# An earlier start of the second attention's first two score tiles, and another order in the feed-forward part

## The edit

Score tiles 0 and 1 of the second attention, with copy, maximum and shift, and the exponential of tile 0, move ahead of `attention(1)` on their engines. The transposed `x` of unit 1 moves with them. GpSimd does both shifts ahead of its eighth weight split, and its list in the feed-forward part is reordered; so is VectorE's. Nothing is computed more or less often.

```diff
-        XT_AT = (..., {1: 2 * UNITS + 1, 4: 2 * UNITS + 2, 8: 2 * UNITS + 3, 12: 2 * UNITS + 4})
+        XT_AT = (..., {1: 2 * UNITS + 2, 5: 2 * UNITS + 3, 12: 2 * UNITS + 4})
...
         def score_bank(i, s):
-            return BANK[2 + (s + i) % 2]
+            return BANK[4] if (i, s) == (1, 1) else BANK[2 + (s + i) % 2]
 # GpSimd
-            for u in range(UNITS):
+            for u in range(2):
                 spread(KB, 0, u)
-                if u >= 2:
-                    inverse_std(UNITS + u + 2)
                 spread(VB, 1, u)
-                if u == 0:
-                    inverse_std(UNITS + 1)
-                split_low(1 + 2 * u)
-                if u == 1:
-                    inverse_std(UNITS + 2)
-                split_low(2 + 2 * u)
-                if u == 1:
-                    inverse_std(UNITS + 3)
+            split_low(1)
+            inverse_std(UNITS + 1)
+            split_low(2)
+            spread(KB, 0, 2)
+            spread(VB, 1, 2)
+            inverse_std(UNITS + 2)
+            split_low(3)
+            inverse_std(UNITS + 3)
+            split_low(4)
+            spread(KB, 0, 3)
+            spread(VB, 1, 3)
+            inverse_std(UNITS + 4)
+            split_low(5)
+            split_low(6)
+            inverse_std(UNITS + 5)
+            split_low(7)
+            shift(1, 0)
+            shift(1, 1)
+            split_low(8)
             attention(1)
 # ScalarE
+                        if i == 1 and t == 0:
+                            act_e.wait_ge(raw_split, 1 + LOADS)
...
             ffn_tail(UNITS - 1, 0)
+            early_scores_out(0)
+            transposed_high(2 * UNITS + 1)
+            early_scores_out(1)
+            exponential(1, 0)
             ffn_tail(UNITS - 1, 1)
             attention(1)
 # VectorE
-            relu_low(CH0)
-            ffn_tail(0, 0)
             top_two(0, 2)
             top_two(0, 3)
             norm_aggregate(UNITS + 1)
             norm_variance(UNITS + 1)
+            relu_low(CH0)
+            ffn_tail(0, 0)
             relu_low(CH0 + 1)
             transposed_low(UNITS + 2)
             norm_stats(UNITS + 2)
+            norm_aggregate(UNITS + 2)
+            norm_variance(UNITS + 2)
             top_two(1, 0)
             relu_low(CH0 + 2)
             top_two(1, 1)
             ffn_tail(0, 2)
-            norm_aggregate(UNITS + 2)
-            norm_variance(UNITS + 2)
             relu_low(CH0 + 3)
             top_two(1, 2)
             top_two(1, 3)
+            ffn_tail(1, 0)
...
                         if u == UNITS - 1:
                             ffn_tail(u, 0)
+                            largest(1, 0)
+                            transposed_low(2 * UNITS + 1)
+                            largest(1, 1)
                         top_two(u, 2)
 # TensorE
                 if c == 1 and u == UNITS - 1:
                     pe.wait_ge(mask_done, 1)
-                    pe.wait_ge(h0_lo, g + 1)
                     scores(1, 0)
+                if c == 2 and u == UNITS - 1:
+                    transpose_x(2 * UNITS + 1)
+                    scores(1, 1)
...
-                if s == 1:
+                if s == VW_AT:
                     transpose_back(UNITS - 1)
-                if s == VW_AT:
                     make_vw1(UNITS - 1)
```

More of the change, by code:

```diff
@@ L252, in flamingo_kernel @@
         AGGR_AT = ({0: 1, 1: 2, 3: 3}, {3: 2 * UNITS + 2, 5: 2 * UNITS + 3, 9: 2 * UNITS + 4})
-        XT_AT = ({0: 1, 2: 2, 4: 3, 7: 4}, {1: 2 * UNITS + 1, 4: 2 * UNITS + 2, 8: 2 * UNITS + 3, 12: 2 * UNITS + 4})
+        XT_AT = ({0: 1, 2: 2, 4: 3, 7: 4}, {1: 2 * UNITS + 2, 5: 2 * UNITS + 3, 12: 2 * UNITS + 4})
         TAIL_GLT, TAIL_GLT_SB, TAIL_GL, TAIL_EXP, TAIL_WT = 15, 16, 16, 17, 18
@@ L264, in flamingo_kernel @@
         VW_AT = 2
+        EARLY = 2
         def score_bank(i, s):
-            return BANK[2 + (s + i) % 2]
+            return BANK[4] if (i, s) == (1, 1) else BANK[2 + (s + i) % 2]
         SPLIT_AT = {4: 0, 5: 1, 6: 2, 8: 3}
@@ L412, in split_low, with shift @@
                                         ewh[:, c, :].bitcast(f32), ALU.subtract).then_inc(raw_split, 1)
+            def shift(i, s):
+                pool.wait_ge(s_max[i], s + 1)
+                v = heads_of(SC[s % 6], LANES)
+                nc.gpsimd.tensor_tensor(v, v, smax[:, s % 6, :, None].to_broadcast([ROWS, LANES, KEYS]),
+                                        ALU.subtract).then_inc(s_sub[i], 1)
             def attention(i):
@@ L421, in attention @@
                                                 ALU.mult).then_inc(p_norm[i], 1)
[L422 to L426, removed]
+                    if s < STEPS[i] and (i == 0 or s >= EARLY):
+                        shift(i, s)
                     if s in AGGR_AT[i]:
@@ L555, in gate_logits_out, with exponential, early_scores_out @@
                 nc.scalar.activation(glT, bank[0:EXPERTS, :], ACT.Copy).then_inc(glT_sb, 1)
+            def exponential(i, t):
+                u, k = divmod(t, PER_UNIT)
+                if i == 1 and k == 0:
+                    act_e.wait_ge(ln_inv, 2 * UNITS + u + 1)
+                act_e.wait_ge(s_sub[i], t + 1)
+                if i == 0:
+                    last = nc.scalar.activation(SC[t % 6], SC[t % 6], ACT.Exp)
+                else:
+                    last = nc.scalar.activation(SC[t % 6], SC[t % 6], ACT.Exp, scale=rs[:, 2 * UNITS + u, k:k + 1])
+                last.then_inc(p_exp[i], 1)
+            def early_scores_out(s):
+                act_e.wait_ge(s_ps[1], s + 1)
+                nc.scalar.activation(SC[s], score_bank(1, s)[:], ACT.Copy).then_inc(s_sb[1], 1)
             def attention(i):
                 for s in range(STEPS[i] + LAG_PT):
-                    if s < STEPS[i]:
+                    if s < STEPS[i] and (i == 0 or s >= EARLY):
                         u = s // UNIT_STEPS[i]
@@ L581, in attention @@
                     t = s - LAG_EXP
[L582 to L591, removed]
+                    if 0 <= t < STEPS[i] and (i, t) != (1, 0):
+                        exponential(i, t)
                     if i == 1 and s == STEPS[1] + LAG_PT - 1:
@@ L871, in transposed_low, with largest @@
                                         ALU.subtract).then_inc(xt_lo, 1)
+            def largest(i, s):
+                dve.wait_ge(s_sb[i], s + 1)
+                if i == 1 and s < 6:
+                    dve.wait_ge(p_norm[0], STEPS[0])
+                nc.vector.reduce_max(smax[:, s % 6, :], heads_of(SC[s % 6], LANES), AX.X).then_inc(s_max[i], 1)
             def attention(i):
                 for s in range(STEPS[i] + LAG_RES):
[L875 to L880, removed]
+                    if s < STEPS[i] and (i == 0 or s >= EARLY):
+                        largest(i, s)
                     if s in AGGR_AT[i]:
@@ L1050, in _ @@
                     if c == 0:
-                        ffn_tail(u - 1, 0)
+                        if u > 2:
+                            ffn_tail(u - 1, 0)
                         norm_aggregate(UNITS + u + 2)
@@ L1227, in attention @@
                 for s in range(STEPS[i] + LAG_AV):
-                    if s < STEPS[i] and (i, s) != (1, 0):
+                    if s < STEPS[i] and (i == 0 or s >= EARLY):
                         scores(i, s)
```

## What the kernel has to compute

```python
x = x + tanh(g_xattn[0]) * attention(layernorm(x), ctx)   # 8 heads, 32 keys
x = x + tanh(g_ffn[0]) * ffn(layernorm(x))                # 128 -> 512 -> 128, relu, top 2 gates
x = x + tanh(g_xattn[1]) * attention(layernorm(x), ctx)   # 16 heads, 32 keys
x = x + tanh(g_ffn[1]) * experts(layernorm(x))            # 8 routed experts, top 4, and a shared one
```

## Baseline

| | us |
|---|---|
| median of 3 runs (346.18 to 347.94) | 347.73 |
| the profiled execution, its own time | 346.36 |
| its span in the profile | 344.5 |
| TensorE busy (93% of the span) | 321.4 |
| VectorE busy (70%) | 242.5 |
| GpSimd busy (62%) | 213.4 |
| ScalarE busy (60%) | 206.6 |

### Its profile

How to read it: one execution, slowest core, us unless ns; L and a number is a source line. 1 busy time by engine, 2 the same in 40 slices (tenths; PEclk the granted TensorE clock), 3 DMA queues, 4 the chain that set the end, 5 groups by cost and what they waited for, 6 DMA issues and landing times.

```text
span 344.5 us, 5467 instructions
## 1 busy us (share of the span) xinstructions
PE 321.4 (93%) x1706; PEld 263.7 (77%) x1706; DVE 242.5 (70%) x636; ACT 206.6 (60%) x376; POOL 213.4 (62%) x188
## 2 busy tenths in 40 slices
PE   4979987899399999899999999999999999999995
PEld 4668975777298898688778888778888778888884
DVE  3888777787768876666786666687666588566664
ACT  2587755373477876476555676555575556555553
POOL 3399439997758980865554565554565654666662
PEclk9999999999789999999999999999999999999999
DMA  7400254200000002600005300004400004400000
GB/s 225 185 1 3 68 207 138 69 2 0 0 2 1 2 0 67 221 0 0 3 0 180 138 0 0 0 0 157 159 0 0 0 0 136 172 8 2 0 2 31
DMA packets 8936, 18.77 MB, mean 54 GB/s; under 512 B 1139, under 2 KB 1620, under 8 KB 8916
## 3 DMA queue, kind: packets, MB, share of 16 engines
q1 hardware_dynamic: 8484, 17.87, 15.4%
q10 hardware_dynamic: 432, 0.66, 0.5%
HBM read 17.40 MB, written 1.11 MB: 54 GB/s over the span
## 4 chain that ended last, share of the span: by engine, by line
PE 70%; DVE 11%; POOL 9%; ACT 4%; DMA 3%; issue 1%; DVEq 0%; ACTq 0%; POOLq 0%
PE bank L1169 13%; PE bank L1171 13%; PE bank L1170 13%; PE bank L1522 6%; PE bank L1524 6%; PE bank L1523 6%; PE bank L1265 3%; POOL ewl L410 2%; POOL arena L425 2%; POOL arena L420 2%; PE bank L1243 2%; POOL rs L395 1%; DVE ssum L888 1%; DVE smax L880 1%; DVE act_lo L974 1%
## 5 line engine op out<-in xcount | busy, mean ns | idle before, releaser
L997 DVE TENSOR_TENSOR bank<-arena,bank 128x512 f32<-128x512 f32 x95 | 66.0, 694 | 62.1 <-POOL arena L483 60.5
L631 ACT ACTIVATE arena<-bank 128x512 f32<-128x512 f32 x95 | 56.8, 598 | 60.7 <-PE bank L1171 60.3
L483 POOL TENSOR_TENSOR arena<-arena 128x512 f32<-128x512 f32 (+1 forms) x47 | 60.8, 1293 | 43.4 <-ACT arena L631 43.4
L1169 PE MATMUL bank<-xt_hi,ewh 128*128 (+2 forms) x193 | 76.7, 397 | 0.0
L1171 PE MATMUL bank<-xt_hi,ewl 128*128 (+2 forms) x193 | 75.5, 391 | 0.0
L1170 PE MATMUL bank<-xt_lo,ewh 128*128 (+2 forms) x193 | 74.9, 388 | 0.0
L1145 DVE TENSOR_TENSOR act_lo<-bank,act_hi 128x512 fp32r<-128x512 f32 x95 | 64.9, 683 | 0.4
L692 ACT ACTIVATE act_hi<-bank 128x512 fp32r<-128x512 f32 x95 | 56.9, 599 | 13.8 <-DVE bank L997 8.9
L1171 PEld LDWEIGHTS bank<-xt_hi,ewl 128*128 128x128 f32 x193 | 36.2, 188 | 8.3
L1170 PEld LDWEIGHTS bank<-xt_lo,ewh 128*128 128x128 f32 x193 | 36.3, 188 | 7.6
L1169 PEld LDWEIGHTS bank<-xt_hi,ewh 128*128 128x128 f32 x193 | 36.3, 188 | 7.2
(11 more groups left out here) (183 smaller groups left out, 569.2 us busy)
## 6 DMA issues: line engine op xcount, KB each, us to landing
arena<-gate_scratch SPq DMA_DIRECT2D x16, 256.0 KB, 6.3
ew_raw<-ew_dram SPq DMA_DIRECT2D x4, 576.0 KB, 3.8
arena<-ew_dram SPq DMA_DIRECT2D x4, 576.0 KB, 4.1
g_hi<-gate_scratch SPq DMA_DIRECT2D x8, 256.0 KB, 3.3
g_lo<-gate_scratch SPq DMA_DIRECT2D x8, 256.0 KB, 4.6
vw<-gate_scratch SPq DMA_DIRECT2D x4, 256.0 KB, 5.7
X<-x_dram SPq DMA_DIRECT2D x3, 256.0 KB, 5.2
out_dram<-X SPq DMA_DIRECT2D x3, 256.0 KB, 2.0
```

What stands on the lines that cost most here:

```text
L483: nc.gpsimd.tensor_tensor(silu[0:rows, r, :], silu[0:rows, r, :], wb[n][0:rows, :], ALU.mult).then_inc(silu_gated, 1)
L631: nc.scalar.activation(silu[:, j % 3, :], hbank(j)[:], ACT.Silu).then_inc(silu_done, 1)
L997: nc.vector.tensor_tensor(vbank(j)[:], silu[:, j % 3, :], vbank(j)[:], ALU.mult).then_inc(act_done, 1)
L1169: nc.tensor.matmul(out_, h, mh, start=True, stop=False)
```

## A guess before measuring

TensorE should set the pace but is starved twice; 4.3 us at the second attention's start plus 1.2 us in the feed-forward part, 5.5 us, gave 342.2 us, 8 times in 10 between 338.5 and 346.0 us.

## Timing with the edit

The edit saved 2.6% of the run time.

The changed kernel took 338.06 us (median of 4 runs, 337.41 to 338.30) against 347.17 us for the kernel before: a ratio of 0.9736, 95% interval 0.9704 to 0.9769, or 9.1 us less. The profiled executions have spans of 344.5 and 336.1 us.

What follows compares the result with a forecast made beforehand.

Steps and rivals of the forecast that it cites:

- the two places named: Start of the second attention, 4.3 us gained, and the feed-forward part, 1.2 us gained.
- The term that was furthest off: Feed-forward part: new order fills GpSimd's 5.8 us idle time with spreads and a split; 1.2 of 2.2 us counted.
- other waits on VectorE may end in its place: Feed-forward part: reason for counting only 1.2 of the 2.2 us TensorE loses waiting for a key spread.
- The second term: Second attention's start: 4.4 us stall plus about 1.5 and 0.9 us lost clock, 6.8 us, less 2.5: 4.3 gained.
- starts no earlier: Second attention: GpSimd's first normalisation, at 87.44 us before, stays there because the 2.70 us eighth split follows the two shifts.
- The cost charged to GpSimd: Second attention's start: 2.5 us off for GpSimd's delayed normalisation and TensorE gaps, and ScalarE's copy behind the first exponential.
- The stated way to a slower kernel: Attention's start starved as long, clock still falls, longer feed-forward list adds 1 to 2 us: 349.5 us; slower 0.06.

## Afterwards

### Why the prediction was right on the way and wrong on the size

**The direction and the two places were right.** The kernel got faster by 9.1 us, and the two places named, the feed-forward part and the start of the second attention, hold all of it. With only the feed-forward reordering the kernel took 343.62 us, with only the early tiles 341.41 us, before 347.21: ratios of 0.9889 and 0.9836, whose product 0.9727 is close to the measured 0.9736. The prediction's 5.5 us, taken from the 347.73 us of the first three runs, were 4.3 for the attention and 1.2 for the feed-forward part; measured were 5.8 and 3.6 us by the medians of these two runs, 5.25 and 3.42 us by the traces of the change. What failed is the size of both terms.

**The term that was furthest off: 1.2 us for the feed-forward part.** It was priced by the one wait that GpSimd could be blamed for, TensorE's 2.2 us for a spread key, and cut because "other waits on VectorE may end in its place". GpSimd was the wrong engine to price. With GpSimd's new list alone the kernel took 347.3 us, nothing gained, although that wait was gone; with VectorE's new list alone it took 342.85 us against 346.15, the whole gain. The list of waits before the change had shown the clue: GpSimd stood idle 5.8 us *for a variance of VectorE*. VectorE had that variance behind a low part of the activations, for which it waited itself, and one of the keys' product. The lines of the kernel before:

```profile
47.76 0.69 DVE L974 SCALAR_TENSOR_TENSOR act_lo<-bank,act_hi 128x512 fp32r<-128x512 f32 x1 [1.31 <-ACT act_hi L522]
48.37 0.68 DVE L863 TENSOR_TENSOR g_lo<-bank,g_hi 128x512 fp32r<-128x512 f32 x1
...
50.46 0.16 DVE L790 TENSOR_REDUCE ve<-mv 128x4 f32<-128x8 f32 x1
...
56.89 1.05 POOL L435 TENSOR_TENSOR arena<-kv,square_sb 128x512 f32<-128x512 f32 x1
```

The variance and the keys with VectorE's new list alone:

```profile
48.02 0.16 DVE L790 TENSOR_REDUCE ve<-mv 128x4 f32<-128x8 f32 x1
...
54.45 1.05 POOL L435 TENSOR_TENSOR arena<-kv,square_sb 128x512 f32<-128x512 f32 x1
```

Moved ahead of them, the variance came at 48.02 and not at 50.46 us, and GpSimd, with its old list, began the spread of the keys 2.44 us earlier by itself, as much as the variance. Two waits of TensorE on VectorE, 0.9 us for the gate weights and 1.3 us for the low part of a product, were in the same list, were not counted, and are gone. 0.9 + 2.2 + 1.3 = 4.4 us, less the 1.2 us of waits for low parts of the activations that came up in their place, is 3.2 of the 3.42 us.

**The second term: of the 6.8 us to be had at the attention's start, 2.5 us were taken off, and about 1.5 would have been right.** The prediction counted 4.4 us in which TensorE stands and 2.4 us of lost clock behind them, and took 2.5 us off for GpSimd, whose eighth weight split stands behind the shifts. The fifth score tile did wait for one late subtraction of VectorE: with this one subtraction moved a step ahead, and nothing else, the wait shrank from 3.74 to 0.28 us and the kernel took 343.73 us against 347.21. That GpSimd's first normalisation "starts no earlier" holds only as counted from the first score tile (8.81 us behind it, before 8.66); it starts 3.27 us earlier (84.17 against 87.44), because the feed-forward part ends sooner. The cost charged to GpSimd was small: TensorE's waits for normalisations, from the first to the last score tile, came to 2.8 us, and to 2.0 us before. Windows from the first to the last score tile, before, after, and with the one subtraction moved:

```profile
78.78:122.50 43.72, 37.45 (x232) 31.81 (x231) 33.25 (x93) 28.25 (x53) 33.97 (x32) 0.92 0.00 1
75.36:113.83 38.47, 35.14 (x233) 29.40 (x231) 32.90 (x93) 28.74 (x53) 34.13 (x32) 1.00 0.01 1
80.02:120.00 39.98, 35.49 (x233) 29.64 (x231) 33.20 (x93) 28.37 (x53) 33.21 (x32) 1.00 0.00 1
```

Each line is from:to, length, then the busy time of TensorE and of the others with instruction counts, and behind these the granted clock. TensorE's idle time fell from 6.27 to 3.33 us, by 2.9 of the 4.4 us; the time that it was busy with the same matmuls fell from 37.45 to 35.14 us, by 2.3 of the 2.4 us. Together they are the 5.25 us won.

**The clock was the part that came back whole.** Before, TensorE stood 4.4 of 5 us, its granted clock fell to 0.50, the lower of its two levels, and the next 6 us lost 2.4 us to it. After, TensorE's gaps in that stretch are at most 1.2 us each and the clock is 1.00 throughout. In the run with only the subtraction moved, TensorE was still idle 4.49 us between the first and the last score tile, against 6.27 before, but in pieces, and the clock stayed at 1.00 there: of the 3.74 us won in that stretch, 1.8 are idle time and 2.0 are clock. The Trainium skill, page "TensorE: Matmul & The Clock Gate", Part 1 (the clock gate), says that the array runs at 1.2 or 2.4 GHz and falls to the lower level after it has idled; the trace agrees, with 0.50 behind the 3.74 us wait.

**The split behind the shifts mattered little.** The prediction made it the reason for its deduction. With the split put ahead of the shifts the kernel took 337.63 us, no difference that can be told from the change: the first normalisation started 1.39 us earlier, and GpSimd then waited for VectorE, so that the third started at 89.08 us against 89.17. The order of these two that the change chose is neither its gain nor a loss that shows.

**The main cause**, then, is VectorE's order, in both places; the prediction had named it at the attention's start and missed it in the feed-forward part. It brings 3.3 us by VectorE's feed-forward list alone (342.85 against 346.15 us), 3.5 us by one of its subtractions alone (343.73 against 347.21 us), and the rest, about 2 us, comes from the early score tiles that fill TensorE's waits for GpSimd. The stated way to a slower kernel (TensorE starved as long as before, the clock falling still) did not come about: TensorE waits for GpSimd, but briefly.

What stays open is how much of the gain is clock that the kernel before lost in its feed-forward part. Its profiled execution lost none there, but is one of its faster ones: of 13 further runs, four had its mean clock over the whole kernel (0.988 to 0.989; median 346.41 us) and nine a lower one (0.979 to 0.985; median 347.28 us), 0.9 us apart. Where those nine lost it no trace shows; with only the early tiles, and so the same feed-forward lists, the clock was 0.57 from 52 to 56 us and 0.71 from 64 to 68 us. Most of the feed-forward gain is not of this kind: in the runs of VectorE's list alone, and of the kernel before beside it, that had the same mean clock (0.988 to 0.990), the medians are 342.98 and 346.15 us, 3.2 us apart. And GpSimd's new list alone never had a mean clock above 0.984, so a part of what it saves may have been lost that way.

### What to carry to other kernels

An engine that waits need not be the one to reorder: follow its wait to the engine that ends it, and look at what stands in that engine's list ahead of the awaited result. The long wait of TensorE cost twice here, once as idle time and once as lost clock behind it; breaking it into short waits brought the clock of that stretch back to 1.00 where the idle time shrank by less than a third (6.27 to 4.49 us with one subtraction moved). When several waits of one engine stand in the same stretch, price all of them that the new order touches, not the one with the best story.

### What the runs showed of the hardware

The granted clock also fell after waits that are short: with the early tiles alone, TensorE waited 0.98 us for the gate weights, ran a row of matmuls of 8 columns, and was at 0.57 from 52 to 56 us. Such a wait does not always bring the fall: the profiled execution of the kernel before waited 0.87 us at the same place and stayed at 1.00, so what decides it is not shown. With VectorE's new list alone that wait is gone, the same small matmuls run without a gap, and the clock is 1.00 from 48 to 56 us (windows):

```profile
48.00:52.00 4.00, 4.00 (x34) 3.78 (x33) 2.06 (x4) 3.42 (x7) 3.74 (x3) 1.00 0.17 66
52.00:56.00 4.00, 3.28 (x14) 2.24 (x13) 3.08 (x18) 0.88 (x4) 4.00 (x3) 1.00 0.64 174
```

On GpSimd a power of 128x4 elements (an inverse deviation, `rs`) took 1.01 us, as long as the multiplication of 128x512 elements (1.05 us), so each inverse deviation that stands among the attention's steps costs its list as much as half a step.
